# A graph network kernel: W2 folded into the gates' input weights during the count stage

## What was changed

W2 is multiplied into the three input weights of the gates: for each gate, W_ih's part is staged raw, turned into `rawT` in four jobs, and multiplied in fp32 with W2 (`W2f`) in sixteen products of 512 columns; four more with `b2col` give the row b2 W_ih. The results are stored to `gate_weights` in DRAM, and are later staged and split without a turn. These steps stand between tiles of the count stage. The W2 stage, the W2 transposes and the count products that fed the b2 term are gone; R itself is split and used by the gates, and count times the folded row is added to the biases on VectorE. Wr0's transposes move to the end of the count stage, and ih_n and three broadcast rows are loaded ahead of the edge attributes.

```diff
+H_AT = 35
+H_TILES = range(H_AT, H_AT + 2 * NT, 2)
+RAW_TILES = [range(1, 9, 2), range(36, 44, 2), range(66, 78, 3)]
+FOLD_TILES = [range(9, 29), range(44, 64), range(78, 158, 4)]
+U_TILES = [64 + NT * n + k for n in range(NT) for k in (0, 2, 5, 7)]
+WR0_TILES = range(158, 166, 2)
...
+STAGED = ["raw_r", "Wl0", "raw_n", "raw_z", "Wr0", "Wl1", "Wr1", "W1a", "ih_r", "hh_r", "ih_n", "hh_n", "ih_z", "hh_z"]
...
 # SyncE
+            sp.dma_start(W2f[:, :, :], W2.rearrange("(b p) k -> p b k", p=P)).then_inc(S["w2_loaded"], 16)
+            stage_weights("raw_r")
             sp.wait_ge(S["const"], 1)
             sp.dma_start(xt[:, 0:NT - 1, :], x[0:(NT - 1) * P, :].rearrange("(n p) d -> p n d", p=P))\
...
+            stage_weights("Wl0")
+            store_folded(0)
+            stage_weights("raw_n")
+            store_folded(1)
+            stage_weights("raw_z")
+            stage_weights("Wr0")
+            store_folded(2)
...
+            sp.wait_ge(S["p_made"], NT)
+            sp.dma_start(cr_b[:, :], gate_weights[0, D, :].partition_broadcast(P)).then_inc(S["gate_extra"], 16)
...
+            stage_weights("ih_n")
             with sp.Fori(0, passes(sp)) as w:
...
 # ScalarE
+            for k in range(KC):
+                raw_out(0, k)
+            act.wait_ge(S["x_loaded"], 32)
...
+            fold_out(0, 0)
             act.wait_ge(S["sums_made"], NT)
...
+                if n == 4:
+                    fold_out(0, 1)
+            fold_out(0, 2)
             hi_part("Wl0", 0)
             hi_part("Wl0", 1)
+            fold_out(0, 3)
             ln_root(0)
...
-            for i in range(3 * KC):
-                nb, oc = i // KC, i % KC
-                act.wait_ge(S["agg_f"], i + 1)
...
 # TensorE
+            def raw_job(g, k):
...
+                for b in range(KC):
+                    last = pe.transpose(bank[5][:, b * P:(b + 1) * P], stage[:, b, k * P:(k + 1) * P], ident[:, :])
+            def fold_step(g, i):
...
+                if j == 0 and k >= 2:
+                    pe.wait_ge(S["fold_out"], item - 1)
+                if k < KC:
+                    last = pe.matmul(o, W2f[:, j, k * P:(k + 1) * P], rawT[:, j, :], start=j == 0, stop=j == KC - 1)
+                else:
...
+                    last = pe.matmul(o[0:1, :], b2col[:, j:j + 1], rawT[:, j, :], start=j == 0, stop=j == KC - 1)
...
             for t in range(FULL):
                 count_tile(t)
...
+                if t in RAW_TILES[0]:
+                    raw_job(0, RAW_TILES[0].index(t))
+                if t in FOLD_TILES[0]:
+                    fold_step(0, FOLD_TILES[0].index(t))
...
+                for g in (1, 2):
+                    if t in RAW_TILES[g]:
+                        raw_job(g, RAW_TILES[g].index(t))
+                    if t in FOLD_TILES[g]:
+                        fold_step(g, FOLD_TILES[g].index(t))
+                if t in WR0_TILES:
+                    job("Wr0", WR0_TILES.index(t))
...
-                pe.matmul(bank[(3, 4, 2)[n // KC]][:, (n % KC) * P:(n % KC + 1) * P], ones_f[:, :],
-                          diag[n % 2][:, :], start=True, stop=True).then_inc(S["cntb_done"], 1)
...
-                for kc in range(KC):
...
-                        last = pe.matmul(bank[2 + i % 4][:, 0:w], w2[a][:, kc, oc * P:(oc + 1) * P],
-                                         RT[b][:, kc, nb * D:nb * D + w], start=kc == 0 and p == 0,
-                                         stop=kc == KC - 1 and p == 2)
...
+                pe.wait_ge(S["RT_lo"], n + 1)
                 product(bank[n % 2], nodes(RT, n), weights("ih_r"), start=False).then_inc(S["r_done"], 1)
-                if n < KC:
-                    job("ih_n", n)
```

More of the change, by code:

```diff
@@ L62 @@
 JOBS = [("Wl0", k) for k in range(KC)]
[L63 to L66, removed]
+JOBS += [("h", n) for n in range(NT)]
+JOBS += [("Wr0", k) for k in range(KC)]
 FIRST_H = KC
@@ L92 @@
 LN_CHUNKS = [(0, NT), (0, NT - 2), (NT - 2, NT)]
-STAGED = ["Wl0", "Wr0", "Wl1", "Wr1", "W1a", "W2", "hh_r", "ih_r", "ih_n", "hh_n", "ih_z", "hh_z"]
-LAST_JOB = {w: JOB[(w, KC - 1)] for w in STAGED}
+STAGED = ["raw_r", "Wl0", "raw_n", "raw_z", "Wr0", "Wl1", "Wr1", "W1a", "ih_r", "hh_r", "ih_n", "hh_n", "ih_z", "hh_z"]
+LAST_JOB = {w: JOB[(w, KC - 1)] for w in STAGED if (w, KC - 1) in JOB}
 LAST_JOB["W1a"] = JOB[("W1b", 0)]
-SLOT = {"Wl0": "A", "Wr0": "B", "Wl1": "A", "Wr1": "B", "W1a": "A", "W1b": "E", "W2": "B", "hh_r": "A",
-        "ih_r": "C", "ih_n": "B", "hh_n": "A", "ih_z": "C", "hh_z": "B"}
+GATES = "rnz"
+NITEM = KC + 1
+SLOT = {"Wl0": "A", "Wr0": "B", "Wl1": "A", "Wr1": "B", "W1a": "A", "W1b": "E", "ih_r": "B", "hh_r": "A",
+        "ih_n": "C", "hh_n": "A", "ih_z": "B", "hh_z": "C"}
 def build_gnn(nc, x, src, dst, edge_attr, Wl0, bl0, Wr0, Wl1, bl1, Wr1, W1, b1, W2, b2, W_ih, W_hh,
@@ L105, in build_gnn @@
     ALU, ACT, AX = mybir.AluOpType, mybir.ActivationFunctionType, mybir.AxisListType
-    weight_rows = {"Wl0": Wl0, "Wr0": Wr0, "Wl1": Wl1, "Wr1": Wr1, "W1a": W1, "W2": W2}
+    weight_rows = {"Wl0": Wl0, "Wr0": Wr0, "Wl1": Wl1, "Wr1": Wr1, "W1a": W1}
+    gate_weights = nc.dram_tensor("gate_weights", (3, D + 1, D), f32, kind="Internal").ap()
     for g, gate in enumerate("rzn"):
-        weight_rows["ih_" + gate] = W_ih[g * D:(g + 1) * D, :]
+        weight_rows["raw_" + gate] = W_ih[g * D:(g + 1) * D, :]
+        weight_rows["ih_" + gate] = gate_weights[GATES.index(gate), 0:D, :]
         weight_rows["hh_" + gate] = W_hh[g * D:(g + 1) * D, :]
@@ L183, in build_gnn @@
         stage = part(10 * KB)("stage", [P, KC, D + ED], f32)
+        cn_b = stage[:, :, D:D + ED]
         asum = [stage[:, j, D:D + ED] for j in range(2)]
@@ L231, in build_gnn @@
         Rtmp = [edge(f"Rtmp{j}", [P, D], f32) for j in range(2)]
-        ones_f = edge("ones_f", [P, P], f32)
-        diag = [edge(f"diag{j}", [P, P], f32) for j in range(2)]
         RT_lo = inside(0, 20)("RT_lo", [P, KC, NP], f32r)
         RT_hi = inside(46, 20)("RT_hi", [P, KC, NP], f32r)
+        cz_b = inside(68, 2)("cz_b", [P, D], f32)
         in_ta = inside(20, 4)
@@ L275, in build_gnn @@
         bl1_b = bias("bl1_b", [P, D], f32)
+        cr_at = bias.at
         b1_b = bias("b1_b", [P, D], f32)
+        cr_b = Part(cr_at, 2 * KB)("cr_b", [P, D], f32)
         G_b = bias("G_b", [P, D], f32)
@@ L296, in build_gnn @@
             u_lo u_whole sums_made
-            racc_zero passed gate again R_all RT_hi RT_lo diag_made cntb_done cntb_out agg_done agg_f agg_hi agg_lo
+            racc_zero passed gate again R_all RT_hi RT_lo
+            w2_loaded raw_pe raw_out fold_pe fold_out gate_hi gate_lo gate_extra r_base n_base z_first
             r_done r_sum r_made n_done n_hn n_mul n_bias n_sum n_made z_done z_sum z_gate z_diff z_mul
@@ L304, in build_gnn @@
         p_gathered = [ctx.enter_context(nc.semaphore(f"s_p_gathered{j}")) for j in range(GB)]
+        fold_stored = [ctx.enter_context(nc.semaphore(f"s_fold_stored{j}")) for j in range(2)]
         x_again = [ctx.enter_context(nc.semaphore(f"s_x_again{j}")) for j in range(2)]
@@ L344, in stage_weights @@
                 if STAGED.index(w):
-                    sp.wait_ge(S["tr_pe"], LAST_JOB[STAGED[STAGED.index(w) - 1]] + 1)
+                    last = STAGED[STAGED.index(w) - 1]
+                    if last.startswith("raw_"):
+                        sp.wait_ge(S["raw_pe"], KC * (GATES.index(last[-1]) + 1))
+                    elif last.startswith("ih_"):
+                        sp.wait_ge(S["gate_lo"], KC * (GATES.index(last[-1]) + 1))
+                    else:
+                        sp.wait_ge(S["tr_pe"], LAST_JOB[last] + 1)
                 rows_of = weight_rows[w]
@@ L351, in _, with store_folded @@
             sp.wait_ge(S["idx_loaded"], 16 * 8)
+            def store_folded(g):
+                for k in range(NITEM):
+                    i = NITEM * g + k
+                    sp.wait_ge(S["fold_out"], i + 1)
+                    if k < KC:
+                        sp.dma_start(gate_weights[g, k * P:(k + 1) * P, :], va[i % 2][:, :])\
+                          .then_inc(fold_stored[i % 2], 16)
+                    else:
+                        sp.dma_start(gate_weights[g, D:D + 1, :], va[i % 2][0:1, :]).then_inc(fold_stored[i % 2], 16)
+            sp.dma_start(W2f[:, :, :], W2.rearrange("(b p) k -> p b k", p=P)).then_inc(S["w2_loaded"], 16)
+            stage_weights("raw_r")
             sp.wait_ge(S["const"], 1)
@@ L361, in _ @@
               .then_inc(S["bias_loaded"], 16)
-            for w in STAGED[1:5]:
+            stage_weights("Wl0")
[5 more added lines that the diff above has]
+            store_folded(2)
+            for w in ("Wl1", "Wr1", "W1a"):
                 stage_weights(w)
-            stage_weights("W2")
+            sp.wait_ge(fold_stored[0], 16 * 8)
+            sp.wait_ge(fold_stored[1], 16 * 7)
+            stage_weights("ih_r")
             sp.wait_ge(S["x1_made"], NT)
@@ L389, in _ @@
```

(173 more changed lines are left out.)

74 lines of the change are left out of this document (15 added, 59 removed).

## The computation

```python
# block 1: h = relu(layernorm(x)); two SAGE layers over (src, dst); x = x + result
h = relu(layernorm(x))
m_in = concatenate([h[src], edge_attr], axis=1)          # 512 + 128
m = relu(m_in @ W1.T + b1) @ W2.T + b2
agg = segment_sum(m, dst, num_segments=1250)
gi = agg @ W_ih.T + b_ih                                 # gates r, z, n of 512 each
gh = h @ W_hh.T + b_hh
r = sigmoid(i_r + h_r); z = sigmoid(i_z + h_z); n = tanh(i_n + r * h_n)
h_new = (1 - z) * n + z * h
x = x + h + batchnorm(h_new)
```

## Baseline

| what | value |
|---|---|
| median of 3 runs | 812.01 us (811.77 to 812.42) |
| the profiled execution: own time, span | 812.81 us, 811.0 us |
| PE busy | 741.5 us (91%) |
| DVE busy | 567.1 us (70%) |
| ACT busy | 331.3 us (41%) |
| POOL busy | 231.6 us (29%) |
| DVE busy from 80 to 100 us, in the count stage | 19.94 of 20 us |
| DVE busy from 20 to 40 us, in the count stage | 15.82 of 20 us |
| granted TensorE clock, mean | 0.986 of full speed |

### Profiler output for the unedited kernel

How to read it: one execution, slowest core, us unless ns; L and a number is a source line. 1 busy time by engine, 2 the same in 40 slices (tenths; PEclk the granted TensorE clock), 3 DMA queues, 4 the chain that set the end, 5 groups by cost and what they waited for, 6 DMA issues and landing times.

```text
span 811.0 us, 10408 instructions
## 1 busy us (share of the span) xinstructions
PE 741.5 (91%) x3461; PEld 580.0 (72%) x3461; DVE 567.1 (70%) x1053; ACT 331.3 (41%) x628; POOL 231.6 (29%) x232
## 2 busy tenths in 40 slices
PE   4467889999999998979999999999999899999994
PEld 2144446888888886867777777777778788788883
DVE  6799997565523445558999999999946442223687
ACT  8553101111320002427888888888833411112110
POOL 1000000000000002347777777677300000345254
PEclk9999999999999999999999999999999999999997
DMA  7111000100020212668888888888511010111243
GB/s 236 18 53 52 1 0 2 53 1 2 0 91 27 93 36 79 241 218 261 264 263 257 246 255 247 251 244 244 188 53 53 1 52 1 53 52 44 87 132 124
DMA packets 56582, 92.70 MB, mean 114 GB/s; under 512 B 6132, under 2 KB 27880, under 8 KB 56526
## 3 DMA queue, kind: packets, MB, share of 16 engines
q0 software_dynamic: 13360, 43.79, 17.7%
q1 hardware_dynamic: 38878, 40.38, 15.9%
q10 hardware_dynamic: 4288, 7.80, 2.8%
HBM read 81.53 MB, written 10.42 MB: 113 GB/s over the span
## 4 chain that ended last, share of the span: by engine, by line
PE 70%; DVE 14%; issue 11%; DMA 2%; DVEq 1%; POOL 1%; ACT 1%; SPq 0%; ACTq 0%; POOLq 0%
PE ps L1238 28%; PE ps L1377 5%; PE ps L1390 5%; PE ps L1379 5%; PE ps L1378 5%; PE ps L1391 5%; PE ps L1323 3%; PE ps L1322 3%; DVE hot_k L836 3%; PE ps L1231 3%; PE ps L1463 3%; PE ps L1366 2%; DVE hot_b L835 2%; DVE AT L849 2%; PE ps L1258 1%
## 5 line engine op out<-in xcount | busy, mean ns | idle before, releaser
L454 POOL DMA_INDIRECT gathered<-p_table,srcI x167 | 158.0, 946 | 67.8 <-issue 49.9
L441 POOL TENSOR_TENSOR xt<-x,h 128x512 f32<-128x512 f32 x10 | 13.1, 1322 | 330.9 <-ACT h L583 330.9
L1002 DVE TENSOR_TENSOR ps<-ps,gathered 128x1024 f32<-128x1024 f32 x84 | 101.9, 1213 | 1.3 <-PE ps L1379 1.2
L1010 DVE SCALAR_TENSOR_TENSOR m_lo<-ps,m_hi 128x1024 fp32r<-128x1024 f32 x84 | 100.5, 1198 | 0.0
L603 ACT ACTIVATE m_hi<-ps 128x1024 fp32r<-128x1024 f32 x84 | 85.4, 1017 | 7.5 <-DVE ps L1002 6.0
L1258 PE MATMUL ps<-hot_k,hot_b 128*128 128x320 f16 x166 | 51.3, 340 | 29.6 <-DVE hot_k L836 29.0
L1323 PE MATMUL ps<-u_lo,AT 128*128 128x512 f32 x200 | 77.9, 389 | 0.0
L1322 PE MATMUL ps<-u_hi,AT 128*128 128x512 f32 x200 | 77.9, 389 | 0.0
L1377 PE MATMUL ps<-W1b_hi,eaT_hi 128*128 128x512 f32 x167 | 73.3, 439 | 0.9 <-DVE m_lo L1010 0.7
L1390 PE MATMUL ps<-m_hi,hot 128*128 128x512 f32 x167 | 66.1, 396 | 0.8 <-DVE m_lo L1010 0.8
L1378 PE MATMUL ps<-W1b_lo,eaT_hi 128*128 128x512 f32 x167 | 66.0, 395 | 0.0
(11 more groups left out here) (241 smaller groups left out, 1631.6 us busy)
## 6 DMA issues: line engine op xcount, KB each, us to landing
ea<-in_edge_attr SPq DMA_DIRECT2D x83, 128.0 KB, 4.0
stage<-in_L_gnn_W_hh SPq DMA_DIRECT2D x3, 1024.0 KB, 5.3
stage<-in_L_gnn_W_ih SPq DMA_DIRECT2D x3, 1024.0 KB, 5.3
gathered<-p_table,srcI POOLq DMA_INDIRECT x167, 4.1
h_stash<-h ACTq DMA_DIRECT2D x10, 256.0 KB, 4.4
p_table<-va ACTq DMA_DIRECT2D x10, 256.0 KB, 3.4
xh_stash<-xt SPq DMA_DIRECT2D x10, 256.0 KB, 8.7
te<-h_stash SPq DMA_DIRECT2D x10, 256.0 KB, 3.0
```

Source lines behind the costliest of these rows:

```text
L454: pool.indirect_dma_start(out=gathered[b][:, j * D:(j + 1) * D], out_offset=None, in_=p_table[:, :], in_offset=bass.IndirectOffsetOnAxis(a ...
L1002: dve.tensor_tensor(psQ[n % QB][:, 0:k], psQ[n % QB][:, 0:k], gathered[n % GB][:, 0:k], ALU.add)\
L1010: dve.scalar_tensor_tensor(m_lo[n % MB][:, 0:w], psQ[n % QB][:, 0:w], 0.0, m_hi[n % MB][:, 0:w].bitcast(f32), ALU.max, ALU.subtract).then_ ...
```

## Expected

The prediction took TensorE as the bound behind the edge stage and VectorE as nearly always busy in the count stage. 812.0 - 36.7 removed + 26 added = 801 us, with 787 to 816 us in 8 of 10 cases.

## Timing with the edit

Run time went up by 2.0%.

The changed kernel took 829.84 us (median of 4 runs, 827.32 to 831.22) against 812.21 us (4 runs, 811.77 to 814.66): a ratio of 1.0199, 95% interval 1.0175 to 1.0223. The two medians are 17.6 us apart, and their quotient is 1.0217, a little above that ratio. So the change costs time, about two per cent, and the time lies outside the range that was forecast. The profiled execution took 828.98 us, with a span of 827.1 us; the span before was 811.0 us, so the two traces are 16.1 us apart.

The account below looks back on a forecast made before the run.

Parts of the forecast that it names:

- The first term: Behind the edge stage: W2 products with the hole after them (33.2 us) and eight transposes (3.5 us) go, 36.7 us removed.
- The other two: Count stage: 26 us added by fold products, transposing jobs and waits; elsewhere: nothing added.
- The price of a product: Count stage: an fp32 fold product of 512 columns takes at least 0.46 us, 0.9 us with two passes each.
- TensorE's own work there is only about half of it: Count stage: VectorE is nearly always busy, TensorE about half, so added work partly hides; 26 us was put down.
- the 54 us: Count stage: time of the 60 added fp32 fold products, before any hiding; 5 us of transposes came on top.
- the forecast's own figures: Count stage, tiles 44 to 63: a tile needs 1.2 us of TensorE against 0.85 of VectorE; 5 us added.
- Early tiles: Start of the count stage: x loads behind W2 and raw weights, third fold column waits for a copy; about 10 us.
- The raw z weights: Count stage: staged only when the n fold is stored, two tiles before they are wanted; 5 us added.
- Ahead of the edge stage: W2 transposes and ten count products go, 1.75 MB of loads precede the first edge attributes; counted as zero.
- The way to "slower": Count stage: fp32 products hide nowhere, 59 us plus 15 us of waits, near 850 us; slower overall had chance 0.19.

## Looking back

### Why the prediction was wrong

The forecast was 801 us: 36.7 us removed behind the edge stage, 26 us added in the count stage, nothing added elsewhere. The first term held: 36.8 us left the three stretches from the state part to the end of the n stage. The other two were too small, by 16.4 us in the count stage and by 10.5 us behind it (5.6 ahead of the edge stage, 0.8 in it and 4.1 in the z stage).

**The main cause.** The fold's work stands in a stage that had too little TensorE time free for it, and the count stage grew by 42.4 us, more than the 36.8 us that the removed W2 stage was worth. The largest part is TensorE's own time for the fp32 products: with 45 of the 60 left out and every wait kept, the first SAGE product came at 149.7 us instead of 171.9, 22.2 us earlier, and the kernel took 807.07 us instead of 829.84. Moving the weight loads ahead of their use took 11.1 us more, down to 138.6 us; before the change it was 129.4 us. With all the products in place the moved loads alone were worth 6.4 us, so the two shares depend on the order in which they are taken.

**The price of a product was right, the room for it was not.** A product was priced at 0.9 us from the twofold record of an fp32 matmul; it measured 0.86 us, with b2 0.95 us, against 0.23 us for an f32r product of the same columns. The step that failed is "TensorE's own work there is only about half of it. So part hides and part does not", with most of the 54 us taken to hide. The trace before already had the better numbers: from the first count product to the first SAGE product TensorE was busy, by the profile, for 82.7 of 115.0 us, 72% and not half. So 32.3 us were free for 59 us of added work, 29.6 of them in front of the count products. Of these 32.3 us the changed kernel used 9.1; TensorE was busy for 51.3 us more, and the stage grew by the difference, 42.2 us (it also began 0.2 us later). Free throughput is not free time at the right moment: one-hot tiles come every 0.55 us at the late pace, a product of 0.86 us is longer than that, and where one stands behind every tile, as in tiles 44 to 63, the tiles come every 1.2 us. (How much the places cost beside the mere amount is argued here; no run separates it.) Section by section, from the starts of the count products (rounded; 42.4 us in all):

| section | forecast growth, us | measured growth, us | with a quarter of the products, us |
|---|---|---|---|
| to tile 29 | 10 | 10.9 | 3.0 |
| tiles 29 to 44 | 0 | 1.6 | 2.5 |
| tiles 44 to 64 | 5 | 7.6 | -1.3 |
| tiles 64 to 78 | 5 | 6.9 | 6.6 |
| tiles 78 to 158 | 6 | 9.1 | 3.1 |
| tile 158 to the first SAGE product | 0 | 6.5 | 6.5 |

The products make the first, third and fifth section; the fourth and the last are the two waits for weights and what follows them: with a quarter of the products and the weights loaded earlier these two grow by 0.8 us and by nothing. For tiles 44 to 63 the forecast's own figures, 1.2 us against 0.85 for each of 20 tiles, give 7 us and not the 5 that it put down.

**Early tiles: right size, wrong reason.** The forecast had x arrive later and the third fold column wait for a copy behind ScalarE's sums. TensorE never waited for that copy: idle time in front of the fold products is 0.8 us in the whole kernel. The early tiles were slow through the products themselves, two of them 1.71 and 2.06 us long at the lower clock: with a quarter of the products 3.0 of the 10.9 us were left. What makes these 3.0 us, the later loads among them, stays open.

**The raw z weights: right.** The forecast saw that they are staged two tiles before use and put 5 us; TensorE waited 5.0 us. Another wait of this kind was overlooked, 5.2 us for Wl1. It comes from Wr0's move to the last tiles, which keeps the staging buffer until the count stage ends; with Wr0 some twenty tiles earlier it was gone. The raw n weights took 5.6 us to load as well, but TensorE waited for them only 0.4 us.

**Ahead of the edge stage: put at zero, measured +5.6 us.** The forecast saw the 1.75 MB in front of the first edge attributes but set them off against the transposes and count products that go. The ten table products did take 33.0 us instead of 37.6 from the first start to the last end. But the gap from the last of them to the first edge transpose grew from 6.5 to 15.4 us. With the loads put behind the edge loads it was 6.5 us again and the kernel took 822.80 us, 7.0 us less.

**The z stage: overlooked, +4.1 us.** The ten VectorE instructions that multiply the folded row by the counts were not in the sum. In the kernel before, TensorE was the bound of the stage until its last 17 us; with the new instructions VectorE is the bound for its last 54 us. Leaving them out brought the stage from 71.5 to 66.8 us and the kernel to 824.56 us.

The way to "slower" that the forecast named, products that hide nowhere, came in part: some 39 us of products left out gave back 22.2 us, so about four tenths of them did hide; with the weights loaded earlier the same 45 products were worth 26.9 us, and three tenths hid. In the 9.2 us that remain with a quarter of the products and the earlier loads, TensorE is busy for 14.1 us more than before the change and idle for 5.0 us less; which of the 15 products, the twelve transposing jobs and the lower clock makes how much was not taken apart.

### What to carry to other kernels

Work that moves from a stage where it costs its full time into gaps of another is priced first by the time that the engine is really free there, read from the trace and not guessed: here 32.3 us were free for 59 us of work. That is only a bound. How long one piece is beside one gap counts too: 60 pieces of 0.86 us went between tiles that had come every 0.57 us late and 0.93 us early, and only 9.1 of the 32.3 us were used. Folding two matrices pays only where the fold costs less than the product that it replaces; in fp32 each product cost nearly four f32r products. When a buffer through which all weights pass gets three more users, follow it to the next user: one of the new loads and the next one behind them kept TensorE waiting for 5 us each. And a wait removed need not come back whole: of 10.6 us of waits 6.4 us did, and the engine waited 4.1 us longer for another one instead.

### What the runs showed of the hardware

Two waits of TensorE in the changed kernel cost more than their length. After the wait of 5.0 us that ended at 96.56 us the granted clock was 0.50 from 96.5 to 100 us, and four transposes took 1.11 us instead of 0.44; after the wait of 5.2 us at the end of the count stage it was 0.50 from 171 to 175 us, and twelve matmuls took 4.72 us instead of 2.76. A granted clock of 0.50 is the lower of the two levels, 1.2 GHz, and 1.00 the upper, 2.4 GHz. Before the change the granted clock was 1.00 through the whole count stage, although TensorE there had waited 4.8 us for a one-hot tile in one piece. The Trainium skill's page "TensorE: Matmul & The Clock Gate" (HAM oscillation — how this bites in real kernels) describes a kernel that starts each burst at the half rate because it waits for a load each time; the trace agrees with that for the two waits above, and the 4.8 us wait of the kernel before is one that was not followed by the lower rate.

An fp32 product of 512 columns held TensorE for 0.86 us against 0.23 us in f32r, 3.7 times as long. The Trainium skill's page "FP8 and Floating Point Precision" (TensorE Precision Notes) says that true FP32 takes four passes through the array; the measured ratio of 3.7 is near that.

In the z stage one and the same VectorE operation on 128x512 elements took 0.70 us or 1.67 us. In the chain of the changed kernel (line 1221 is a multiply of two SBUF operands):

```profile
...
775.34 1.67 DVE tb L1221
...
781.57 0.70 DVE tb L1221
...
787.15 1.67 DVE tb L1221
...
```

All four of the long ones began while a GpSimd instruction was under way, and none of the six short ones did. The additions that read PSUM took 0.69 us each, also the two that began under a GpSimd instruction. GpSimd was busy for about half of that stretch. The Trainium skill's page "Advanced Engine Details and Errata" (GPSIMD Details) says that GpSimd shares a read and a write interface with VectorE and conflicts with instructions that have two SBUF inputs; the trace agrees with that, but no run here took GpSimd's work away.
